# Softmax row tiles of 32 queries from each of four heads, in a grouped-query attention kernel

### What does this kernel compute?

```python
q, k = rope(xn @ Wq + bq), rope(xn @ Wk + bk)     # 32 query heads, 8 key heads, 128 wide
v = xn @ Wv + bv
qg = q.reshape(B, G, R, S, D)                     # G = 8 groups of R = 4 heads, S = 1024
scores = einsum('bgrsd,bgtd->bgrst', qg, k) / sqrt(D)
scores = where(causal, scores, finfo.min)         # query s sees keys t <= s
probs = softmax(scores)
ctx = einsum('bgrst,bgtd->bgrsd', probs, v)
out = ctx @ Wo + bo
```

### What was edited?

A softmax row tile becomes 32 queries (`SUB`) of each of the four heads. Row tile k of query tile i holds queries 32k to 32k + 31 of it, so its row ends after `i*128 + (k+1)*32` keys. `qT` is stored by row tiles, `[S // 32, 4, 32]`, so that its 128 columns are 32 queries of four heads; the rope on GpSimd writes it in that order. Scores, maximum, exponential and normalisation take the row's own width, the mask shrinks from 128x128 to 128x32, and the probabilities stand flush right, with zeros behind the row that are written once. The transposes and the context products keep their width; `ctx` is put back in the order of heads where it is read. The first score of query tiles 0 and 4 waits for the queries of all four heads, and the first scores are moved behind the first three ffn products.

```diff
+SUB = P // R
+def row_start(ls):
+    return S - P * (ls % 2 == 0) - (ls % NT + 1) * P
+def row_width(ls, k):
+    return ls % NT * P + (k + 1) * SUB
-def score_parts(i):
+def score_parts(i, k):
     half = NT // 2
     if i < half:
-        return [(0, max(2, i + 1))]
-    cut = half - (i == half)
-    return [(0, cut), (cut, i + 1)]
+        return [(0, row_width(i, k))]
+    if i == half:
+        return [(0, (half - 1) * P), (half - 1, 2 * P)]
+    return [(0, HALF), (half, row_width(i, k) - HALF)]
...
-        qT_hi = sb("qT_hi", [P, R, S], F32R)
+        qT_hi = sb("qT_hi", [P, S // SUB, R, SUB], F32R)
...
-                pool.tensor_tensor(hi, straight[:, b], rot[:, b], ALU.add).then_inc(rope_hi, 1)
+                pool.tensor_tensor(hi, in_row_tiles(straight[:, b]), in_row_tiles(rot[:, b]), ALU.add)\
+                    .then_inc(rope_hi, 1)
...
             def exp_head(it, ls, h):
-                w = (ls % NT + 1) * P
+                a, w = row_start(ls), row_width(ls, h)
-                act.activation(probs_of(ls)[:, h, 0:w], score_ps[h % 2][:, b:b + w], ACT.Exp, bias=neg_max[:, h:h + 1],
+                act.activation(probs_of(ls)[:, h, a:a + w], score_ps[h % 2][:, b:b + w], ACT.Exp, bias=neg_max[:, h:h + 1],
...
-                    act.activation(ctx_hi[:], ctx_ps[:, :], ACT.Copy).then_inc(ctx_hi_done, 1)
+                    act.activation(in_heads(ctx_hi[:, :]), of_row_tiles(ctx_ps[:, :]), ACT.Copy).then_inc(ctx_hi_done, 1)
...
             def row_max(it, ls, h):
-                w = (ls % NT + 1) * P
+                w = row_width(ls, h)
-                dve.tensor_tensor(o[:, w - P:w], o[:, w - P:w], mask[:], ALU.add).then_inc(masked, 1)
+                dve.tensor_tensor(o[:, w - SUB:w], o[:, w - SUB:w], tri[:], ALU.add).then_inc(masked, 1)
...
-                if i % (NT // 2) == 0:
-                    pe.wait_ge(roped, rope_index(it, gl, i // (NT // 2), Q_UNIT + h) + 1)
-                q_hi, q_lo = qT_hi[:, h, i * P:(i + 1) * P], qT_lo[:, h, i * P:(i + 1) * P]
+                if i % (NT // 2) == 0 and h == 0:
+                    pe.wait_ge(roped, rope_index(it, gl, i // (NT // 2), Q_UNIT + R - 1) + 1)
+                q_hi, q_lo = (t[:, i * R + h].rearrange("p h s -> p (h s)") for t in (qT_hi, qT_lo))
                 base = score_base(i)
-                for first, last_block in score_parts(i):
-                    m = (last_block - first) * P
+                for first, m in score_parts(i, h):
...
-            score(0, 0, 0)
-            score(0, 0, 1)
             pe.wait_ge(turn_lo, PRE_TURNS)
             fill(0, 0, "A")
...
-            for n in range(4):
+            for n in range(3):
                 ffn(n)
+            score(0, 0, 0)
+            score(0, 0, 1)
+            fill(0, 0, "B")
             score(0, 0, 2)
-            ffn(4)
+            for n in range(3, 6):
+                ffn(n)
             score(0, 0, 3)
-            for n in range(5, NT):
+            for n in range(6, NT):
                 ffn(n)
-            fill(0, 0, "B")
             fill(0, 0, "C")
```

More of the change, by code:

```diff
@@ L41 @@
 UNITS = 2 + R
+SUB = P // R
+CONSTS = 2 + R
+CLEARS = R - 1
 K_UNIT, V_UNIT, Q_UNIT = 0, 1, 2
@@ L175, in score_base, with key_columns @@
     return P if i == NT // 2 else 0
-def score_parts(i):
+def row_start(ls):
[3 more added lines that the diff above has]
+def score_parts(i, k):
     half = NT // 2
     if i < half:
-        return [(0, max(2, i + 1))]
-    cut = half - (i == half)
-    return [(0, cut), (cut, i + 1)]
-def key_blocks(t, gl, first, end):
+        return [(0, row_width(i, k))]
+    if i == half:
+        return [(0, (half - 1) * P), (half - 1, 2 * P)]
+    return [(0, HALF), (half, row_width(i, k) - HALF)]
+def key_columns(t, gl, first, width):
     half = NT // 2
+    j, slot = first % half, half_slot(gl, first // half)
+    if j * P + width <= HALF:
+        return t[:, slot, j * P:j * P + width]
     blocks = t.rearrange("p s (b t) -> p (s b) t", t=P)
-    places = [half_slot(gl, j // half) * half + j % half for j in range(first, end)]
-    step = places[1] - places[0]
-    return blocks[:, places[0]:places[-1] + 1:step, :]
+    here, there = slot * half + j, half_slot(gl, 1) * half
+    return blocks[:, here:there + 1:there - here, :]
 def build(nc, x, wq, wk, wv, wo, biases, bo, cos_t, sin_t, aw, b_t, br, out):
@@ L221, in build @@
         v_lo = sb("v_lo", [P, 3, HALF // P, D], F32R)
-        qT_hi = sb("qT_hi", [P, R, S], F32R)
-        qT_lo = sb("qT_lo", [P, R, S], F32R)
+        qT_hi = sb("qT_hi", [P, S // SUB, R, SUB], F32R)
+        qT_lo = sb("qT_lo", [P, S // SUB, R, SUB], F32R)
         w_hi = sb("w_hi", [P, UNITS, KT, D], F32R)
@@ L244, in build @@
         mask = sb("mask", [P, P])
+        tri = sb("tri", [P, SUB])
         neg_max = sb("neg_max", [P, R])
@@ L321, in build @@
         consts_done = sem("consts_done")
+        cleared = sem("cleared")
         biases_set = sem("biases_set")
@@ L348, in split_dst, with in_row_tiles, in_heads, of_row_tiles @@
             if unit == K_UNIT:
-                return kT_hi[:, half_slot(gl, c), :], kT_lo[:, half_slot(gl, c), :]
-            h = unit - Q_UNIT
-            return qT_hi[:, h, c * HALF:(c + 1) * HALF], qT_lo[:, h, c * HALF:(c + 1) * HALF]
+                return tuple(in_row_tiles(t[:, half_slot(gl, c), :]) for t in (kT_hi, kT_lo))
+            tiles = slice(c * (HALF // SUB), (c + 1) * (HALF // SUB))
+            return qT_hi[:, tiles, unit - Q_UNIT, :], qT_lo[:, tiles, unit - Q_UNIT, :]
+        def in_row_tiles(t):
+            return t.rearrange("p (b s) -> p b s", s=SUB)
+        def in_heads(t):
+            return t.rearrange("p (h k s) -> p k h s", k=R, h=R)
+        def of_row_tiles(t):
+            return t.rearrange("p (k h s) -> p k h s", k=R, h=R)
         @block.sync
@@ L459, in rope @@
                 pool.wait_ge(rope_summed, n + 1)
-                pool.tensor_tensor(lo, straight[:, b], hi.bitcast(F32), ALU.subtract).then_inc(roped, 1)
+                pool.tensor_tensor(lo, in_row_tiles(straight[:, b]), hi.bitcast(F32), ALU.subtract).then_inc(roped, 1)
             def set_biases(g, slot):
@@ L472, in _, with clear, set_tri @@
                                pattern=[[-1, P]], channel_multiplier=1).then_inc(consts_done, 1)
+            def clear(probs, k):
+                end = probs.shape[2]
+                pool.memset(probs[:, k, end - P + (k + 1) * SUB:end], 0.0).then_inc(cleared, 1)
+            def set_tri():
+                pool.wait_ge(consts_done, 2)
+                for h in range(R):
+                    rows = slice(h * SUB, (h + 1) * SUB)
+                    pool.tensor_copy(tri[rows, :], mask[rows, rows]).then_inc(consts_done, 1)
+            set_tri()
+            pool.wait_ge(consts_done, CONSTS)
             pool.wait_ge(bias_loaded, 16)
             set_biases(0, 0)
+            for k in range(R - 1):
+                clear(probs_even, k)
             pool.wait_ge(bo_loaded, 16)
@@ L496, in _ @@
             add_bo(7)
+            pool.wait_ge(turned, x_turn(NT - 1) + 1)
+            clear(probs_odd, 0)
+            pool.wait_ge(gated_in, NT)
+            clear(probs_odd, 1)
+            pool.wait_ge(low_turned, 2)
+            clear(probs_odd, 2)
             rope(0, *ended_job(0, "B"), cos=True)
@@ L570, in normalise @@
                 n = it * (STEPS * R) + ls * R + h
-                w = (ls % NT + 1) * P
+                a, w = row_start(ls), row_width(ls, h)
                 act.wait_ge(inv_done, n + 1)
-                act.activation(probs_of(ls)[:, h, 0:w], probs_of(ls)[:, h, 0:w], ACT.Copy,
+                act.activation(probs_of(ls)[:, h, a:a + w], probs_of(ls)[:, h, a:a + w], ACT.Copy,
                                scale=row_inv[:, h:h + 1]).then_inc(probs_done, 1)
@@ L878, in _ @@
             first_rope(Q_UNIT + 3)
-            dve.wait_ge(consts_done, 2)
+            dve.wait_ge(consts_done, CONSTS)
             row_max(0, 0, 0)
@@ L935, in one_pass @@
                     dve.wait_ge(ctx_hi_done, it * STEPS + ls + 1)
-                    lo_part(ctx_lo[:], ctx_ps[:, :], ctx_hi[:]).then_inc(ctx_lo_done, 1)
+                    lo_part(in_heads(ctx_lo[:, :]), of_row_tiles(ctx_ps[:, :]), in_heads(ctx_hi[:, :])).then_inc(ctx_lo_done, 1)
                     softmax_at(n)
@@ L1003, in score @@
                     pe.wait_ge(exps, n - 1)
-                if i % (NT // 2) == 0:
-                    pe.wait_ge(roped, rope_index(it, gl, i // (NT // 2), Q_UNIT + h) + 1)
-                q_hi, q_lo = qT_hi[:, h, i * P:(i + 1) * P], qT_lo[:, h, i * P:(i + 1) * P]
+                if i % (NT // 2) == 0 and h == 0:
+                    pe.wait_ge(roped, rope_index(it, gl, i // (NT // 2), Q_UNIT + R - 1) + 1)
+                q_hi, q_lo = (t[:, i * R + h].rearrange("p h s -> p (h s)") for t in (qT_hi, qT_lo))
                 base = score_base(i)
-                for first, last_block in score_parts(i):
-                    m = (last_block - first) * P
```

(9 more changed lines are left out.)

### What does the profiler show before the change?

The page is one execution under the profiler, slowest core; times in us unless marked ns, Lnnn a source line. Parts: engine busy times, 40 slices in busy tenths (PEclk is TensorE's granted clock), DMA queues, the critical chain, the costliest instruction groups (busy, mean ns, idle before and its releaser), DMA issues.

```text
span 1055.2 us, 14801 instructions
## 1 busy us (share of the span) xinstructions
PE 1017.3 (96%) x5272; PEld 845.7 (80%) x5272; DVE 638.4 (60%) x1334; ACT 728.7 (69%) x1375; POOL 604.0 (57%) x522
## 2 busy tenths in 40 slices
PE   6799999999999999999999999999999999999997
PEld 5668888888888888888888888888888888887875
DVE  7956656565655566565655665656565556656674
ACT  3447777676866777676866776767686777767764
POOL 3879653685548836488346965368454883647000
PEclk9999999999999999999999999999999999999999
DMA  5110100011001100001000110001100110000000
GB/s 191 40 41 21 51 11 1 21 41 30 11 1 31 40 21 11 21 21 52 1 11 21 31 41 11 1 21 41 31 11 1 41 32 20 11 1 21 21 21 21
DMA packets 33658, 28.00 MB, mean 27 GB/s; under 512 B 1840, under 2 KB 26928, under 8 KB 33584
## 3 DMA queue, kind: packets, MB, share of 16 engines
q1 hardware_dynamic: 32336, 25.43, 8.1%
q10 hardware_dynamic: 1248, 1.62, 0.4%
HBM read 24.95 MB, written 2.10 MB: 26 GB/s over the span
## 4 chain that ended last, share of the span: by engine, by line
PE 88%; DVE 4%; ACT 4%; issue 2%; DMA 1%; POOL 1%; ACTq 0%; POOLq 0%
PE turn L1127 11%; PE proj L985 7%; PE proj L987 7%; PE proj L986 7%; PE ctx L1157 6%; PE ctx L1161 6%; PE ctx L1159 6%; PE score L1013 6%; PE ctx L957 6%; PE score L1015 6%; PE score L1014 6%; PE ctx L959 5%; PE ctx L958 5%; ACT ctx_hi L675 1%; ACT rot L554 1%
## 5 line engine op out<-in xcount | busy, mean ns | idle before, releaser
L700 DVE TENSOR_TENSOR pT_lo<-turn,pT_hi 128x512 fp32r<-128x512 f32 x288 | 194.6, 686 | 152.6 <-ACT pT_hi L660 151.8
L660 ACT ACTIVATE pT_hi<-turn 128x512 fp32r<-128x512 f32 x288 | 164.7, 595 | 94.6 <-PE turn L1127 93.7
L722 DVE TENSOR_REDUCE neg_max<-score 128x1 f32<-128x128 f32 (+7 forms) x256 | 194.0, 758 | 8.7
L449 POOL TENSOR_TENSOR straight<-straight,cos_sb 128x512 f32<-128x512 f32 x38 | 48.9, 1287 | 222.7 <-ACT rot L554 222.7
L985 PE MATMUL proj<-xT_hi,w_hi 128*128 128x512 f32 x372 | 149.1, 401 | 3.5 <-DVE xT_lo L700 1.9
L1013 PE MATMUL score<-kT_hi,qT_hi 128*128 128x512 f32 (+2 forms) x384 | 136.6, 356 | 9.8 <-ACT probs_odd L561 7.6
L987 PE MATMUL proj<-xT_hi,w_lo 128*128 128x512 f32 x372 | 145.6, 391 | 0.0
L986 PE MATMUL proj<-xT_lo,w_hi 128*128 128x512 f32 x372 | 145.2, 390 | 0.0
L1015 PE MATMUL score<-kT_hi,qT_lo 128*128 128x512 f32 (+2 forms) x384 | 131.4, 342 | 0.0
L1014 PE MATMUL score<-kT_lo,qT_hi 128*128 128x512 f32 (+2 forms) x384 | 130.8, 341 | 0.0
L1157 PE MATMUL ctx<-pT_hi,v_hi 128*128 128x512 f32 x288 | 129.3, 449 | 1.2 <-DVE pT_lo L700 1.2
(11 more groups left out here) (101 smaller groups left out, 2030.1 us busy)
## 6 DMA issues: line engine op xcount, KB each, us to landing
stage<-wq SPq DMA_DIRECT2D x32, 256.0 KB, 2.8
stage<-wo SPq DMA_DIRECT2D x32, 256.0 KB, 2.6
acc<-x SPq DMA_DIRECT2D x4, 512.0 KB, 6.3
stage<-wk SPq DMA_DIRECT2D x8, 256.0 KB, 2.8
stage<-wv SPq DMA_DIRECT2D x8, 256.0 KB, 2.8
out<-acc SPq DMA_DIRECT2D x8, 256.0 KB, 2.0
cos_sb<-cos_t ACTq DMA_DIRECT2D x1, 512.0 KB, 5.3
sin_sb<-sin_t ACTq DMA_DIRECT2D x1, 512.0 KB, 6.1
```

The lines of the kernel that those rows point to most:

```text
L700: return dve.tensor_tensor(out_lo, src_ps, hi.bitcast(F32), ALU.subtract)
L722: dve.tensor_reduce(neg_max[:, h:h + 1], o, AX.X, ALU.max, negate=True).then_inc(max_done, 1)
```

### How fast was the old version?

| | |
|---|---|
| time, median of 3 | 1057.62 us (1056.23 to 1058.63) |
| the profiled execution | 1057.0 us, span 1055.2 us |
| granted TensorE clock, mean | 0.998 |
| busy: PE | 1017.3 us (96%) |
| busy: PE weight load | 845.7 us (80%) |
| busy: ACT | 728.7 us (69%) |
| busy: DVE | 638.4 us (60%) |
| busy: POOL | 604.0 us (57%) |
| chain of waits: PE, DVE, ACT | 88%, 4%, 4% |

### Did it help?

Faster: a run takes 0.87% less time than it did.

The changed kernel takes 1047.76 us (median of 4 runs, 1046.36 to 1050.14), the kernel before in the same comparison 1057.32 us: ratio 0.9913, 95% interval 0.9891 to 0.9934. It is faster, by about 9.6 us, and the prediction said 1048 us.

A forecast was written before the change was run, and what follows sets the result against it. TensorE, 96% busy, was taken to bound the kernel. 8 to 11 us less TensorE time and perhaps 1 us from softmax, against 1 to 2 us lost at the start, summed to about -9.5 us: 1048 us, range 1040 to 1072.

The forecast's parts named there:

- TensorE sets the end: Whole kernel: TensorE is busy 96% of the span with 88% of the chain of waits; a change pays by TensorE time removed.
- TensorE loses 8 to 11 us of matmuls: Score matmuls, all query tiles: fewer columns take 8 to 11 us off TensorE; other matmuls keep their sizes.
- The parts over 256 columns: Last score parts of query tiles 2, 3, 6, 7: 18,432 columns dropped at 0.43 ns each, 7.9 us.
- Narrow matmuls gain at most 12 ns each, 2.9 us: Score matmuls of tiles 0, 1, 5 cut below 256 columns: at most 12 ns each, 240 of them, 2.9 us.
- the weight load sets these distances: Narrow matmuls on TensorE: 128-column transposes come every 0.108 us, read as the time to load new weights.
- Shorter mask, maximum, exponential and normalisation bring perhaps 1 us: Softmax on VectorE and ScalarE: the work gets shorter, but TensorE waits little for it; perhaps 1 us comes back.
- Waiting for the queries of all four heads costs no stall: First score of tiles 0 and 4: queries land at 227.5 us, score starts at 228.9, 1.4 us slack, no steady-state stall.
- The start loses 1 to 2 us: Start of the kernel: 1 to 2 us lost where the first scores move back.
- The rival, narrow matmuls at a quarter of the rate and 1083 us: fp32r scores under 256 columns at 1.7 ns a column: some 30 us on tiles 1, 5, 3 us on 0; slower overall 0.27.

### Why was the prediction right, and two of its terms were not?

The main cause of the measured gain is that TensorE streams fewer columns in the score matmuls. With the scores alone put back to full width, the kernel took 1055.03 us instead of 1047.76 us: 7.3 of the 9.6 us went. The second cause is shorter work on VectorE and ScalarE: with the softmax alone put back, 4.5 us went. The two shares overlap, since each cut is worth more beside the other. Over the last seven of eight groups, cutting only the scores gave 4.9 us, cutting only the softmax 3.7 us, both together 10.4 us, and with both undone nothing was left (0.1 us slower). Most of what they gain only together lies in one step, in which query tile 3 is scored: 0.7 us with the softmax cut alone, nothing with the scores cut alone, 2.0 us with both.

**TensorE sets the end: right.** It was busy 96% of the span before and after.

**TensorE loses 8 to 11 us of matmuls: right in kind, too large.** The parts over 256 columns, those of query tiles 2, 3, 6 and 7, were put at 7.9 us, with 0.43 ns a column. The mean durations follow that line (448 columns 365 ns, 288 columns 294 ns), but with only these put back the kernel lost 6.3 us. Most of the difference is in tile 2: its shorter scores no longer cover the way of the transposed probabilities through ScalarE and VectorE, and TensorE waits 3.0 us for them instead of 1.2.

**Narrow matmuls gain at most 12 ns each, 2.9 us: the bound held, the sum was too large.** With these padded to 256 columns again the kernel took 1050.39 us, which can't be told from the changed kernel's time with certainty; the steps in the trace give 1.8 us for eight groups. The third of three narrow matmuls, and the matmul behind them, each start 0.11 us after the one ahead, whether they have 160 or 224 columns; that was foreseen. The matmul after next then starts 0.30 us behind its predecessor instead of 0.24 us, which was not: behind 160 columns the triple gains nothing (0.60 us from its first matmul to that one, 0.59 before). That the weight load sets these distances is a reading; no run here varied the load. The Trainium skill ("TensorE: Matmul & The Clock Gate", section "LDWEIGHTS (loading the stationary operand)") puts a load at P / 1.2 ns, where P is the number of columns of the weights; for 128 that is an estimate of 107 ns. The trace agrees as to the distance, with loads that start 0.11 us apart (193.79 and 193.90 us in the changed kernel), though the record of a single load is 0.19 us long.

**Shorter mask, maximum, exponential and normalisation bring perhaps 1 us: this step failed.** With the softmax alone back at full width the kernel took 1052.27 us, 4.5 us more; with full-width scores the cut softmax was still worth 2.4 us against the kernel before. The prediction held that TensorE waits little for this work, and gave no row for it. The listed waits look like that, but part of the waiting is in stalls of about 0.1 us that no idle time is written for: in the step that scores tile 4, whose scores didn't change, VectorE's mask and maximum delayed the low part of the context, and the output's second matmul started 0.34 us behind its first, 0.23 us after the change. The output of this step made 0.9 us of the step's 1.0 us over seven groups. Shorter matmuls make it worse, as the same softmax chain then has less to hide behind: its cut was worth 5.5 us over these groups where the scores were cut, and 3.7 us where they weren't. The step that scores tile 3 shows it. With the scores cut and the softmax at full width, a pair of its projection matmuls starts 0.34 us apart in the second group; in the kernel before, and with both cuts, it starts 0.23 to 0.24 us apart.

**Waiting for the queries of all four heads costs no stall: right.** The slack at tile 4 shrank from 1.4 to 0.9 us, and no score matmul is listed as waiting for GpSimd.

**The start loses 1 to 2 us: about right in size, not in the place.** The first output came 0.95 us later, but the scores that were moved back had caught up by then: the last score matmul ahead of it started at 73.33 us, at 73.36 us before. TensorE then waited for the low part of wo, which GpSimd makes:

```profile
73.70 0.47 PE L957 MATMUL ctx<-wo_hi,ctx_hi 128*128 128x512 f32 x1
```

```profile
74.65 0.47 PE L1008 MATMUL ctx<-wo_hi,ctx_hi 128*128 128x512 f32 x1 [1.03 <-POOL wo_lo L465]
```

The first line is of the kernel before. The changed kernel and the five kernels derived from it for the experiments all list this wait, at 1.0 to 1.1 us; the kernel before doesn't.

**The rival, narrow matmuls at a quarter of the rate and 1083 us: fell.** A 160-column score takes 273 ns, one of 256 columns 281 ns.

The columns were put at 7.9 + 2.9 = 10.8 us and gave 7.3 us when all were put back together, or 8.1 us by their two parts; the softmax was put at 1 us and gave 4.5. So a term about 3 us too large and one over 3 us too small offset each other, and that 1048 us came out so closely is luck. The sum of 9.5 us is also not exact: its terms as stated allow 7 to 11 us.

### What carries over to other kernels?

Where one engine is 96% busy, take the price of a cut from start-to-start distances, two matmuls beyond the one that is cut, and look at what the cut one was covering. Stalls of about 0.1 us didn't appear as idle time here: compare the same pair of matmuls in a step with and without a wait. A cut on the bounding engine and one on the chain that feeds it can be worth more together than the sum of the two; here they gave 4.9 and 3.7 us alone and 10.4 together.

### What did the runs show of the hardware?

The first output comes at another time in each of these traces, by more than the edits explain. In the kernel with full-width scores it came at 78.57 us, 3.9 us later than in the changed kernel, and most of that was lost where the two run the same code, ahead of the first scores. These are two sets of transposes on TensorE, in the changed kernel and then in the other:

```profile
12.14 0.63 PE L1093 MATMUL turn<-ident,probs_odd 128*128 128x128 f32 x4 [0.39 <-DVE xT_lo L751]
...
19.82 0.60 PE L1093 MATMUL turn<-ident,probs_odd 128*128 128x128 f32 x4
```

```profile
12.07 1.08 PE L1093 MATMUL turn<-ident,probs_odd 128*128 128x128 f32 x4 [0.34 <-DVE xT_lo L751]
...
23.13 0.60 PE L1093 MATMUL turn<-ident,probs_odd 128*128 128x128 f32 x4
```

From the first to the second the one takes 7.7 us and the other 11.1. Just ahead of the second, projection matmuls started 0.23 us apart in the one and 0.43 us apart in the other, whose granted clock was 0.74 between 20 and 25 us, where the one had 1.00. The clock has two levels, so 0.74 is a mixture of 2.4 and 1.2 GHz. In both, TensorE had waited for its inputs in the same places until then (0.4 us before these transposes, 1.9 us before the projections), so the traces don't show why only one of them was slow. 3.9 us is as much as several of the differences above, which is why they were taken from steps behind the start as well as from the times.

The wait for wo at the start has this behind it. Before, VectorE's conversion of wo was over when GpSimd began on the next key:

```profile
61.62 0.69 DVE L787 TENSOR_TENSOR wo_lo<-stage,wo_hi 128x512 fp32r<-128x512 f32 x1
...
62.97 1.29 POOL L449 TENSOR_TENSOR straight<-straight,cos_sb 128x512 f32<-128x512 f32 x1 [6.28 <-ACT rot L554]
```

After, the last ffn products are later on TensorE, VectorE's conversion of wo follows them, and the two engines work at the same time:

```profile
63.02 1.68 POOL L477 TENSOR_TENSOR straight<-straight,cos_sb 128x512 f32<-128x512 f32 x1 [6.22 <-ACT rot L605]
...
65.01 1.64 DVE L838 TENSOR_TENSOR wo_lo<-stage,wo_hi 128x512 fp32r<-128x512 f32 x1
```

Both are slower there: three GpSimd instructions took 1.68, 1.45 and 1.62 us instead of 1.29, 1.28 and 1.29, and VectorE's last two took 1.51 and 1.64 us instead of 0.42 and 0.69. The traces of all five experiments, which keep the new start, show the three on GpSimd so, within 0.03 us. That each is slow because the other runs is the likely reading; no run moved the one without the other.
